# A fused masked-attention and mixture-of-LoRA block on eight cores: two store queues, an earlier mask load and an early pass of squares

### What does this kernel compute?

```python
x = x + layernorm(einsum(layernorm(x), weight * block_mask))      # 4096 x 4096 weight
h = layernorm(x)
base   = h @ base_W.T                                             # 4096 x 4096
logits = h @ gate_W.T                                             # 28 experts
top2   -> softmax of the two -> gate_full
hr     = einsum('nd,erd->ner', h, lora_A) * (gate_full * 2)       # rank 8
x = x + layernorm(base + einsum('ner,eor->no', hr, lora_B))
```

### What does the change do?

Of the 32 stores of the first two blocks, every second one is issued by SyncE instead of ScalarE; they keep their buffers and semaphores. GpSimd loads mask pieces 8 and 9 ahead of tiles 14 and 15 instead of behind them, and ScalarE sums pieces 8 to 11 after other evictions than before. The squares of x - mean(x) are taken after evictions 58 to 121, one after each, from two buffers of their own in `misc`, which SyncE fills with a separate read of x; the quarters that `between` needs are still read later, and those reads now begin only after the last square.

```diff
-SQUARES = {121: [0, 1], 122: [2, 3], 123: [4], 124: [5], 125: [6, 7], 126: [8],
...
-           [63]}
-SQUARES_TH = {2: [30, 31]}
+SP_STORES = 32
+
+
+SQUARES = {58 + n: n for n in range(4 * NT)}
...
+    def vx(n):
+        return misc[:, SLOT + (n % 2) * 2048:SLOT + (n % 2 + 1) * 2048].bitcast(F32)
...
# GpSimd
-            for t in range(2, NT):
+            for t in range(2, NT - 2):
                 token_rows(t)
-            mask_of(8, 4)
+            mask_of(8, 2)
+            token_rows(NT - 2)
+            token_rows(NT - 1)
+            mask_of(10, 2)
             columns(2)
...
# SyncE
+            d = 0
+            for kind, job, tiles in steps():
+                for t in tiles if kind == "a" else []:
+                    if d < SP_STORES and d % 2:
+                        sy.wait_ge(c_ev, CNT.out_of["a", job.n0, t])
+                        sy.dma_start(stg["a"][t][:, job.n0:job.n0 + job.nw],
+                                     evs[:, (d % 4) * SW:(d % 4) * SW + job.nw]
+                                     ).then_inc(s_st[d % 4], 16)
+                    d += 1
+
...
                 if n == 0:
                     what, m = CNT.item_free[LAST_MISC]
                     sy.wait_ge(free_sem[what], m)
+                    sy.wait_ge(c_xv, 4 * NT)
...
+            sy.wait_ge(c_nm, 1)
+            for n in range(4 * NT):
+                t, c = n // 4, n % 4
+                if n >= 2:
+                    sy.wait_ge(c_xv, n - 1)
+                sy.dma_start(vx(n), x_ap[t * 128:(t + 1) * 128,
+                                         c * 1024:(c + 1) * 1024]
+                             ).then_inc(s_vx[n % 2], 16)
             between(G0, 6)
             between(G1, 5)
...
# ScalarE
-                sc.wait_ge(s_xr[b], 16 * (uses + 1))
-                sc.activation(junk[:], xr(n), AF.Square, bias=S("nm0", n // 4),
+                wait_use(sc, s_vx, n)
+                sc.activation(junk[:], vx(n), AF.Square, bias=S("nm0", n // 4),
                               accum_out=S("xv", n)).then_inc(c_xv, 1)
...
-            after = {1: [6, 7], CNT.mm_of["a", 0, 15]: [8, 9],
-                     CNT.mm_of["a", 0, 15] + 1: [10], CNT.mm_of["a", 0, 15] + 2: [11]}
+            after = {1: [6, 7], CNT.mm_of["a", 0, 14]: [8], CNT.mm_of["a", 0, 15]: [9],
+                     CNT.mm_of["a", NW, 13]: [10], CNT.mm_of["a", NW, 15]: [11]}
...
-                        sc.wait_ge(c_ev, ev)
-                        sc.dma_start(dst, src).then_inc(s_st[d % 4], 16)
+                        if not (d < SP_STORES and d % 2):
+                            sc.wait_ge(c_ev, ev)
+                            sc.dma_start(dst, src).then_inc(s_st[d % 4], 16)
                         d += 1
...
-                        for n in SQUARES.get(m, []):
-                            squares(n)
+                        if m in SQUARES:
+                            squares(SQUARES[m])
...
# VectorE, in between(t)
+                    b, uses, _ = XR[n]
+                    v.wait_ge(s_xr[b], 16 * (uses + 1))
```

More of the change, by code:

```diff
@@ L438, in build @@
     s_xr = [sem(f"s_xr{i}") for i in range(6)]
+    s_vx = pair("s_vx")
     s_x1w = pair("s_x1w"); c_tg = sem("c_tg")
@@ L801, in squares @@
             def squares(n):
-                b, uses, _ = XR[n]
                 if n == 0:
@@ L857, in _ @@
                         u += 1
-                    for n in SQUARES_TH.get(t, []):
-                        squares(n)
                 elif kind == "h":
```

### Where does the old version spend its time?

How to read it: one execution, slowest core, us unless ns; L and a number is a source line. 1 busy time by engine, 2 the same in 40 slices (tenths; PEclk the granted TensorE clock), 3 DMA queues, 4 the chain that set the end, 5 groups by cost and what they waited for, 6 DMA issues and landing times.

```text
span 2104.2 us, 27934 instructions; the slowest of 8 cores (2076.1 to 2104.2 us)
## 1 busy us (share of the span) xinstructions
PE 1948.0 (93%) x10562; PEld 1018.1 (48%) x10562; DVE 760.8 (36%) x1537; ACT 535.0 (25%) x1401; POOL 81.0 (4%) x154
## 2 busy tenths in 40 slices
PE   0679799999999999789999998999999999999896
PEld 0557686444444444344564444444446444444342
DVE  6546334423134258656065365100005132101055
ACT  0213122111111133433412345221110111111144
POOL 2000000000000000000000000000000000000000
PEclk9889899999999999899999999999999999999998
DMA  9993998755498757885758886545414898749786
GB/s 153 170 171 63 154 153 141 143 97 100 83 152 148 165 170 217 226 181 132 181 117 203 209 217 178 125 98 102 83 40 128 212 236 242 177 83 206 175 266 229
DMA packets 84084, 332.89 MB, mean 158 GB/s; under 512 B 9456, under 2 KB 44272, under 8 KB 63600
## 3 DMA queue, kind: packets, MB, share of 16 engines
q0 software_dynamic: 21600, 167.47, 48.2%
q1 hardware_dynamic: 23184, 132.16, 18.9%
q10 hardware_dynamic: 39168, 31.47, 4.8%
HBM read 416.74 MB, written 81.79 MB: 237 GB/s over the span
## 4 chain that ended last, share of the span: by engine, by line
PE 70%; DMA 16%; DVE 7%; ACT 3%; issue 2%; another core or an unknown queue 1%; DVEq 0%; ACTq 0%; POOL 0%; SPq 0%; POOLq 0%
PE ps L759 65%; DMA misc<-x 8%; DMA stga<-evs 3%; PE ps L736 3%; PE ps L771 2%; DMA ring<-bw 2%; DVE xT L1100 2%; DVE bst L1104 2%; DMA misc<-wt 1%; DVE misc L1096 1%; DMA ring<-wtn 1%; PE ps L723 1%; ACT ps L883 1%; ACT evs L881 1%; ACT junk L810 1%
## 5 line engine op out<-in xcount | busy, mean ns | idle before, releaser
L759 PE MATMUL ps<-ring,xT 128*128 128x512 bf16 (+1 forms) x8064 | 1627.4, 362 | 46.0 <-ACT ps L883 20.8
L759 PEld LDWEIGHTS ps<-ring,xT 128*128 128x128 bf16 x8064 | 795.3, 99 | 847.1 <-issue 67.7
L881 ACT ACTIVATE evs<-ps 128x512 bf16<-128x512 f32 (+1 forms) x272 | 148.2, 545 | 1147.8 <-PE ps L759 513.3
L759 PE MATMUL ps<-misc,xT 128*128 128x257 bf16 (+1 forms) x1024 | 175.2, 331 | 22.1 <-DMA xT<-xp 11.6
L939 DVE TENSOR_REDUCE msum<-reg 128x2 f32<-128x2048 bf16 x52 | 118.3, 2284 | 109.7 <-DMA reg<-mk 109.7
L883 ACT ACTIVATE ps<-ps 128x512 f32<-128x512 f32 (+1 forms) x288 | 155.9, 541 | 0.0
L964 DVE TENSOR_SCALAR ring<-ring,bm 128x512 bf16<-128x512 bf16 (+1 forms) x264 | 74.1, 358 | 219.1 <-DMA ring<-wtw 197.0
L759 PEld LDWEIGHTS ps<-misc,xT 128*128 128x128 bf16 x1024 | 101.7, 100 | 91.9 <-issue 22.9
L1130 DVE COPY sst<-ps 128x28 f32<-128x28 f32 x16 | 3.0, 185 | 319.8 <-PE ps L736 319.8
L810 ACT ACTIVATE junk<-misc,sst 128x1024 bf16<-128x1024 f32 x64 | 73.5, 1148 | 171.7 <-DMA misc<-x 149.3
L1200 DVE TENSOR_SCALAR misc<-xT,sst 128x2048 f32<-128x2048 bf16 x16 | 20.5, 1283 | 266.3 <-DMA y<-misc 266.0
(11 more groups left out here) (107 smaller groups left out, 621.5 us busy)
## 6 DMA issues: line engine op xcount, KB each, us to landing
ring<-bw POOLq DMA_DIRECT2D x29, 2048.0 KB, 16.9
misc<-x SPq DMA_DIRECT2D x64, 512.0 KB, 10.1
ring<-wtw POOLq DMA_DIRECT2D x15, 2048.0 KB, 20.4
reg<-mk POOLq DMA_DIRECT2D x56, 512.0 KB, 7.6
y<-misc SPq DMA_DIRECT2D x24, 1024.0 KB, 11.4
xT<-xp POOLq DMA_DIRECT2D x16, 1024.0 KB, 82.1
xT<-stga SPq DMA_DIRECT2D x16, 1024.0 KB, 9.6
x1s<-xT SPq DMA_DIRECT2D x16, 1024.0 KB, 12.1
```

What stands on the lines that cost most here:

```text
L759: ins = pe.matmul(b[:, 0:ow], lhsT(t, k), w[:, (k - k0) * sw:(k - k0) * sw + ow], start=(k == 0), stop=(k == KC - 1 and not low))
L881: sc.activation(out, p, AF.Copy, accum_out=acol[:, col:col + 1])
```

### What were the times without the change?

| What | Value |
|---|---|
| median of 3 runs | 2099.17 us (2097.83 to 2111.33) |
| profiled execution, its time | 2105.78 us |
| span shown (slowest core, core 1) | 2104.2 us |
| mean granted TensorE clock, the eight cores | 0.974 to 0.981 |
| TensorE busy | 1948.0 us, 93% |
| VectorE, ScalarE busy | 760.8 us, 535.0 us |
| GpSimd's casting queue (q0) | 167.47 MB, 48.2% of sixteen DMA engines' span |
| SyncE's queue (q1) | 132.16 MB, 18.9% |
| ScalarE's queue (q10) | 39,168 packets, 31.47 MB, 4.8% |
| squares of x on ScalarE (64) | 73.5 us busy, 1148 ns each, 171.7 us idle before them |

### Did it help?

The edit saved 1.5% of the run time.

The changed kernel takes 2073.80 us (median of 4, 2072.58 to 2076.58); the kernel before, run beside it, 2102.92 us. The ratio is 0.9853, 95% interval 0.9822 to 0.9884. That is 29 us faster by the two medians and some 31 us by the ratio, inside the forecast range and 22 us above the forecast time. Executions in which the cores of a die show a much lower clock and take some per cent longer are left out of all ratios. The profiled execution took 2076.58 us; its slowest core (core 7) spans 2075.0 us, TensorE is busy 1933.9 us, the granted clocks are 0.980 to 0.984.

The account below looks back on a forecast made before the run. TensorE, busy for 93% of the span, was taken as the bound, so only its gaps could be won: 18 + 5 + 4 + 18 + 5 = 50 us, less 3 us for the second read, gave 2052 us, between 2028 and 2080 us.

Parts of the forecast that it names:

- the second read of x: Over some 440 us in which TensorE never waits: 33.6 MB, about 100 us of all sixteen engines, charged at 3 us.
- The start: Before 230 us: two queues land stores about twice as fast; 18 of 23.0 us diagonal waits go, 4 us of clock.
- The mask pieces: At the third block's 13.3 us wait for masked weights: one sum and one load happen earlier, taking 5 us off.
- Squares off ScalarE between the products: Between 800 and 1300 us: squares gone early win back 18 of 20.8 us of bank waits and 5 us of clock.
- The named way to the other side: Around 600 to 700 us: late masks and weights stall TensorE about 12 us at five blocks; 2115 us; slower 0.04.

### Why was the prediction right in range and direction and wrong by 22 us?

The kernel was forecast at 2052 us, 47 us faster; it came out some 31 us faster by the ratio (0.9853). Two gains of about 23 and 35 us were made, and one loss of about 27 us: 23 + 35 - 27 = 31. The main cause of the shortfall is that loss: the second read of x held up the loads of masks and weights, and TensorE waited 16.5 to 25.2 us for them on every core.

**The start: right in its mechanism, near in size.** The forecast was that two store queues halve the landing time of a store, that centring then keeps up, and that the start gains 18 us there, 5 us on the wait for the third block's weights and 4 us of clock, 27 in all. Stores landed in 12.6 us in place of 23.0, TensorE's wait for the diagonals of the tile means, with which tiles are centred, fell from 23.0 to 6.6 us, and the third block began 20 to 27 us earlier, by core. With the stores and mask pieces kept and the early pass undone, the kernel ran at 0.9891 of the kernel before, 23 us.

**The mask pieces: a wait moved, not removed.** I took 5 us off the wait for the third block's weights, since one mask sum and one load happen earlier. That wait did fall, from 14.4 to 10.8 us on the mean of the eight cores, and to some 13.3 us with the stores alone. But a late tile, now loaded behind mask pieces 8 and 9, was waited for instead: the waits for tile rows were 10.3 us on the mean with the stores alone and 12.7 us with the mask pieces too. With the stores alone the ratio was 0.9899 against 0.9891 with both, inside either interval, so no gain of the mask pieces is shown.

**Squares off ScalarE between the products: right, and undersized.** I expected 18 us of bank waits and 5 us of clock. From the start of the same matmuls (703.20 us before, 708.72 us after, on the weight piece behind the one that came late) to the end of the span takes 1401.0 us before and 1366.3 us after: 35 us. The ratios say the same: 0.9891 with the early pass undone and 0.9722 with it, but without its last 26 reads of x, are 1.7% apart, some 35 us. Some 28 us of waits for ScalarE between 750 and 1400 us are gone, one of 5.7 us for masked weights came, and the waits behind 1400 us fell by 3 us, from 11.5 to 8.6; that makes 25 us. The other 10 us are no waits. Windows of these stretches, before and then after (length; busy time of PE, PEld, DVE, ACT and POOL; PEclk, the granted clock; DMA share; GB/s):

```profile
850.00:900.00 50.00, 42.01 (x192) 18.72 (x193) 38.01 (x98) 24.56 (x50) 0.00 (x0) 0.83 0.76 216
900.00:950.00 50.00, 44.03 (x222) 20.49 (x221) 24.03 (x54) 18.50 (x40) 1.08 (x2) 0.93 0.86 192
...
1250.00:1300.00 50.00, 42.85 (x265) 22.09 (x263) 23.77 (x44) 19.86 (x45) 1.56 (x2) 0.97 0.92 218
1300.00:1350.00 50.00, 48.65 (x236) 22.46 (x237) 21.22 (x48) 16.53 (x30) 1.58 (x3) 0.93 0.61 133
```

```profile
850.00:900.00 50.00, 50.00 (x257) 23.63 (x256) 40.80 (x103) 13.88 (x30) 0.53 (x1) 1.00 0.95 255
...
950.00:1000.00 50.00, 44.33 (x220) 20.54 (x219) 21.24 (x46) 12.78 (x32) 1.80 (x3) 0.93 0.86 189
```

The clock was below full in four of these stretches and is in one. Of the clock's two levels, 1.2 and 2.4 GHz, the lower was thus granted for part of these stretches, in which TensorE had waited. PE's busy time times what the clock lacks of 1.00 comes to 7, 3, 1 and 3 us before and 3 us after, an estimate: some 11 us, about what is left over.

**The second read of x: the step that failed.** I charged 3 us for 33.6 MB, on the ground that it is spread over 440 us in which TensorE never waits. That averaged over stages with different limits. In the blocks that run over only eight tiles, from about 540 us on, masks and weights needed the casting queue for 83.5% of the DMA engines' time, and one weight piece was ready, masked, only 3 us before TensorE wanted it (686.35 and 689.39 us). With the second read taking 23.9% there, a mask piece landed in 9.9 us in place of 6.9, the chain of sixteen mask pieces and three weight pieces that ends with this piece took 140 us in place of 113, and TensorE waited 16.5 to 25.2 us on every core, with a granted clock of 0.88 from 600 to 700 us, where 339 matmuls ran in place of 465: 27 us lost.

**This is the main cause of the outcome's distance from the forecast, and it is shown.** With the early pass and its read undone and the rest of the change kept, no core waited for masked weights there, though TensorE came some 20 us earlier than before. With the early pass alone added to the kernel before, all cores waited 16.2 to 23.2 us there and the kernel gained only 0.4%. With just the last 26 of the 64 reads left out, the wait fell to at most 3.7 us and the ratio from 0.9853 to 0.9722, worth some 27 us; with nearly all the earlier reads left out instead, the wait stayed and the ratio was 0.9840. The squares stood at the same places in both, so the reads and not ScalarE's work are the cause.

**That the time fell inside the range is in part luck.** The loss was 24 us larger than charged, and the gain of the squares 12 us larger than expected. With only the 23 us expected of the squares the sum would be 23 + 23 - 27 = 19 us, some 2084 us, an estimate, and above the range's end of 2080 us.

**The named way to the other side did come, in part.** The prediction's way to a slower kernel was that the new reads push masks and weights late, about 12 us at each of five blocks, to 2115 us. It came chiefly as one wait of about 20 us, with 2 us at another piece on the core shown. Before 540 us there was room, with the casting queue at 43.5% of the engines from 420 to 540 us before the change, and leaving out the reads there made the kernel no faster (0.9840 against 0.9853). The wait of 5.7 us for masked weights near 986 us is not the late reads' doing: with them left out, 4.6 us of it stood, on the slowest core of each. Its cause was not sought.

What also stays open: whether the pass can keep all its reads and lose the wait. Packing it closer ahead of 540 us brought the wait for masked weights to 8.1 us but made ScalarE hold banks for 27.3 us, and the ratio was 0.9895; a gentler placing, or more than two buffers, was not tried.

### What carries over to other kernels?

Price added traffic in the stage with the least room, not over the stretch that it is spread on: read that stage's DMA share, and the margin between a piece being ready and being wanted; 3 us of margin in a chain of dependent loads is none. "TensorE never waits here" says nothing about how near it is to waiting. Small stores beside a saturated casting queue are worth a second issuing queue, and latency-bound work on an engine that also frees banks is worth moving out of the way, if its new place can bear its loads.

### What did the runs show of the hardware?

A 64 KB store (128 rows of 512 bytes) that has to share the DMA engines with a saturated casting queue landed in 23.0 us on one issuing queue and in 12.6 us on two, and in the same 90 us 20 stores were issued in place of 14, although the bytes of a store were the same. The reverse holds too: reads on SyncE's queue taking 23.9% of the engines brought the casting queue from 83.5% to 69.4% and stretched a mask load of 512 KB from 6.9 to 9.9 us, although the casting queue moved 167.47 MB over the span in both kernels.
